# Down projections over 192 rows: chunks of 96 and 96 in place of 128 and 64

## The edit

The 192 rows are taken as two chunks of 96 partitions (`H = I // 2`), each with the full three matmuls of `product`, six matmuls in all where there were five. The weights' low part gets both chunks, the transposes of `hid` write 96 partitions each, `hid` no longer holds 64 columns twice, and the weights arrive in one transfer of 96 partitions by 1,024 values, with one copy on ScalarE and one subtraction on VectorE where there were two of each. The host lays the weights out to fit.

```diff
+    H = I // 2
...
-    sdn = sb("sdn_hi", [P, 2, 2 * D], F32R), sb("sdn_lo", [P, 2, D], F32R)
+    sdn = pair("sdn", [P, 2, 2 * D])
...
-                    sp.dma_start(dn_raw[:, slot, 0:D], dnv[0:P, :]).then_inc(loaded, 16)
-                    sp.dma_start(dn_raw[0:I - P, slot, D:2 * D], dnv[P:I, :]).then_inc(loaded, 16)
+                    sp.dma_start(dn_raw[0:H, slot, :], dnv).then_inc(loaded, 16)
...
-                act.activation(to_dn[0][:, 0:D], dn_raw[:, slot, 0:D], ACT.Copy)
-                act.activation(to_dn[0][0:I - P, D:2 * D], dn_raw[0:I - P, slot, D:2 * D],
-                               ACT.Copy).then_inc(weights_high, 1)
+                act.activation(to_dn[0][0:H, :], dn_raw[0:H, slot, :], ACT.Copy).then_inc(weights_high, 1)
...
-            act.activation(hidT[0][:, q % 2, :], ps_hidT[:, q % 2, 0:HP], ACT.Copy).then_inc(hidT_high, 1)
+            act.activation(hidT[0][0:H, q % 2, :], ps_hidT[0:H, q % 2, 0:HP],
+                           ACT.Copy).then_inc(hidT_high, 1)
...
-                subtract(dve, to_dn[1], dn_raw[:, slot, 0:D], to_dn[0][:, 0:D])
-                last = subtract(dve, to_dn[0][I - P:P, D:2 * D], dn_raw[0:I - P, slot, D:2 * D],
-                                     to_dn[0][0:I - P, D:2 * D])
+                last = subtract(dve, to_dn[1][0:H, :], dn_raw[0:H, slot, :], to_dn[0][0:H, :])
...
-            dve.tensor_tensor(hid[:, q % 2, 0:I], silu[:, q % 2, :], ps_gu[:, q % 2, I:2 * I], ALU.mult)
-            dve.tensor_tensor(hid[:, q % 2, I:HP], silu[:, q % 2, P:I], ps_gu[:, q % 2, I + P:2 * I],
+            dve.tensor_tensor(hid[:, q % 2, :], silu[:, q % 2, :], ps_gu[:, q % 2, I:2 * I],
                               ALU.mult).then_inc(hid_made, 1)
...
-                last = pe.transpose(ps_hidT[:, q % 2, cols(c)], hid[:, q % 2, cols(c)], ident[:, :])
+                last = pe.transpose(ps_hidT[0:H, q % 2, cols(c)], hid[:, q % 2, cols(c, H)], ident[:, :])
...
-            (h_hi, h_lo), (w_hi, w_lo) = [h[:, q % 2, :] for h in hidT], weights(j, q)[1]
-            product(pe, out, (h_hi[:, 0:P], h_lo[:, 0:P]), (w_hi[:, 0:D], w_lo), half != 1, False)
-
-
-            pe.matmul(out, h_hi[:, P:HP], w_hi[:, D:2 * D], start=False, stop=False)
-            last = pe.matmul(out, h_lo[0:I - P, P:HP], w_hi[0:I - P, D:2 * D], start=False, stop=half != 0)
+            w_dn = weights(j, q)[1]
+            for c in range(2):
+                last = product(pe, out, [h[0:H, q % 2, cols(c)] for h in hidT],
+                               [w[0:H, cols(c, D)] for w in w_dn],
+                               half != 1 and c == 0, half != 0 and c == 1)
```

More of the change, by code:

```diff
@@ L883, in experts @@
     sgu = pair("sgu", [P, 2, GU])
-    sdn = sb("sdn_hi", [P, 2, 2 * D], F32R), sb("sdn_lo", [P, 2, D], F32R)
+    sdn = pair("sdn", [P, 2, 2 * D])
     xgT = pair("xgT", [P, 3, D])
-    assert RAW * (GU + 2 * D) + XG * D + 4 * GU + 12 * D <= 12 * C * D + 2 * C * E
+    assert RAW * (GU + 2 * D) + XG * D + 4 * GU + 14 * D <= 14 * C * D + 2 * C * E
     gu = pair("gu", [P, RING, GU])
-    dn = sb("dn_hi", [P, RING, 2 * D], F32R), sb("dn_lo", [P, RING, D], F32R)
+    dn = pair("dn", [P, RING, 2 * D])
     tab = sb("tab", [P, E, 2])
@@ L893, in experts @@
     silu = sb("silu", [P, 2, I])
-    hid = sb("hid", [P, 2, HP])
+    hid = sb("hid", [P, 2, I])
     hidT = pair("hidT", [P, 2, HP])
@@ L1127, in piece @@
             to_gu, to_dn = split_target(kind, n)
-            act.wait_ge(raw_loaded[slot][part], loads * (16 if part < 2 else 32))
+            act.wait_ge(raw_loaded[slot][part], loads * 16)
             if part < 2:
@@ L1240, in low_hidT @@
             dve.wait_ge(hidT_high, hidden_step(j, q) + 1)
-            subtract(dve, hidT[1][:, q % 2, :], ps_hidT[:, q % 2, 0:HP],
-                     hidT[0][:, q % 2, :]).then_inc(hidT_low, 1)
+            subtract(dve, hidT[1][0:H, q % 2, :], ps_hidT[0:H, q % 2, 0:HP],
+                     hidT[0][0:H, q % 2, :]).then_inc(hidT_low, 1)
         def up(j, q):
             dve.wait_ge(silu_ready, hidden_step(j, q) + 1)
-            dve.tensor_tensor(hid[:, q % 2, 0:I], silu[:, q % 2, :], ps_gu[:, q % 2, I:2 * I], ALU.mult)
-            dve.tensor_tensor(hid[:, q % 2, I:HP], silu[:, q % 2, P:I], ps_gu[:, q % 2, I + P:2 * I],
+            dve.tensor_tensor(hid[:, q % 2, :], silu[:, q % 2, :], ps_gu[:, q % 2, I:2 * I],
                               ALU.mult).then_inc(hid_made, 1)
@@ L1488 @@
             axis=1)) for h in range(2)]),
-        "shared_down": np.ascontiguousarray(arr(L0_ffn_shared_down_w).T).reshape(2, I, D),
+        "shared_down": np.ascontiguousarray(
+            arr(L0_ffn_shared_down_w).T.reshape(2, 2, I // 2, D).transpose(0, 2, 1, 3)).reshape(2, I // 2, 2 * D),
         "gate_up": np.ascontiguousarray(
             arr(L0_ffn_gate_up_proj).reshape(E, C, P, 2 * I).transpose(0, 2, 1, 3)).reshape(E, P, C * 2 * I),
-        "down": np.ascontiguousarray(arr(L0_ffn_down_proj)),
+        "down": np.ascontiguousarray(
+            arr(L0_ffn_down_proj).reshape(E, 2, I // 2, D).transpose(0, 2, 1, 3)).reshape(E, I // 2, 2 * D),
     }
```

## The computation

```python
H, I = 512, 192
gx = xp[buf_tok]                                    # (E, CAP, H)
gu = jnp.einsum('ech,ehi->eci', gx, gate_up_proj)   # 512 -> 2 * 192
g, u = jnp.split(gu, 2, axis=-1)
hid = jax.nn.silu(g) * u                            # (E, CAP, 192)
eo = jnp.einsum('eci,eih->ech', hid, down_proj) * buf_w[..., None]
routed = jnp.zeros((T + 1, h), x.dtype).at[buf_tok.reshape(-1)].add(eo.reshape(-1, h))[:T]
shared = jax.nn.silu(xf @ shared_gate_w.T) * (xf @ shared_up_w.T) @ shared_down_w.T
```

## Where the time went without the edit

| | us |
|---|---|
| median of 3 runs | 957.44 |
| profiled execution, its own time | 960.14 |
| span of its trace | 958.1 |
| PE (TensorE matmul) busy | 833.0 (87%) |
| PEld (TensorE weight load) busy | 676.5 (71%) |
| DVE (VectorE) busy | 614.1 (64%) |
| ACT (ScalarE) busy | 459.6 (48%) |
| POOL (GpSimd) busy | 356.0 (37%) |

### Profiler output for the unedited kernel

The page is one execution under the profiler, slowest core; times in us unless marked ns, Lnnn a source line. Parts: engine busy times, 40 slices in busy tenths (PEclk is TensorE's granted clock), DMA queues, the critical chain, the costliest instruction groups (busy, mean ns, idle before and its releaser), DMA issues.

```text
span 958.1 us, 13403 instructions
## 1 busy us (share of the span) xinstructions
PE 833.0 (87%) x4032; PEld 676.5 (71%) x4032; DVE 614.1 (64%) x1299; ACT 459.6 (48%) x847; POOL 356.0 (37%) x290
## 2 busy tenths in 40 slices
PE   4999999699978999679534999999999999999960
PEld 3888877488756878458333778888888888888840
DVE  6346675357646568242670768888888888888820
ACT  4243242233323332220320568788888887888820
POOL 1001104241061311710165335556556656575430
PEclk9999999799998999769766999999999999999985
DMA  6822332123221242000751399999999999999648
GB/s 225 306 84 93 131 127 89 44 88 132 87 89 44 99 165 88 2 0 12 248 182 32 103 279 317 310 320 325 321 316 311 303 329 307 311 298 333 138 60 170
DMA packets 70893, 172.86 MB, mean 180 GB/s; under 512 B 11120, under 2 KB 11504, under 8 KB 67696
## 3 DMA queue, kind: packets, MB, share of 16 engines
q1 hardware_dynamic: 50224, 128.21, 39.4%
q0 software_dynamic: 20624, 44.14, 20.1%
HBM read 142.28 MB, written 38.70 MB: 189 GB/s over the span
## 4 chain that ended last, share of the span: by engine, by line
PE 76%; DVE 8%; another core or an unknown queue 5%; issue 5%; ACT 2%; DMA 1%; SPq 0%; DVEq 0%; POOL 0%; ACTq 0%; POOLq 0%
PE bank L837 10%; PE bank L838 10%; PE bank L839 10%; PE ps_gu L837 7%; PE ps_gu L839 7%; PE ps_gu L838 7%; PE ps_dn L1360 4%; PE ps_hidT L1341 4%; PE ps_xgT L1326 3%; PE ps_dn L837 2%; PE ps_dn L1359 2%; PE ps_dn L839 2%; PE ps_dn L838 2%; PE bank L719 2%
## 5 line engine op out<-in xcount | busy, mean ns | idle before, releaser
L358 POOL DMA_INDIRECT table<-rows,slot x96 | 98.6, 1027 | 143.7 <-DVEq L644 115.9
L1207 DVE TENSOR_TENSOR gu_lo<-gu_raw,gu_hi 128x768 fp32r<-128x768 f32 x128 | 121.7, 951 | 0.3
L1130 ACT ACTIVATE gu_hi<-gu_raw 128x768 fp32r<-128x768 f32 x128 | 106.9, 841 | 0.0
L1090 POOL DMA_INDIRECT xg<-x_rows,idx_all x76 | 87.7, 1154 | 29.9 <-issue 21.3
L1106 POOL DMA_INDIRECT second_sum<-eo,idx_all x38 | 67.9, 1787 | 79.3 <-ACT eo L1195 42.1
L837 PE MATMUL ps_gu<-gu_hi,xgT_hi 128*128 128x384 f32 x256 | 92.2, 360 | 1.3 <-DVE xgT_lo L1207 1.3
L1106 POOL DMA_INDIRECT out_rows<-eo,idx_all x38 | 68.6, 1806 | 61.0 <-ACT eo L1195 48.6
L839 PE MATMUL ps_gu<-gu_hi,xgT_lo 128*128 128x384 f32 x256 | 86.8, 339 | 0.0
L838 PE MATMUL ps_gu<-gu_lo,xgT_hi 128*128 128x384 f32 x256 | 86.7, 339 | 0.0
L387 ACT ACTIVATE qT_hi<-bank 128x512 fp32r<-128x512 f32 x32 | 19.1, 598 | 119.3 <-PE bank L839 119.3
L1246 DVE TENSOR_TENSOR hid<-silu,ps_gu 128x192 f32<-128x192 f32 x96 | 33.9, 353 | 60.8 <-ACT silu L1153 44.8
(11 more groups left out here) (176 smaller groups left out, 2405.0 us busy)
## 6 DMA issues: line engine op xcount, KB each, us to landing
gu_raw<-gate_up_in SPq DMA_DIRECT2D x128, 384.0 KB
dn_raw<-down_in SPq DMA_DIRECT2D x64, 256.0 KB
dn_raw<-down_in SPq DMA_DIRECT2D x64, 128.0 KB
x_rows<-pbuf SPq DMA_DIRECT2D x17, 256.0 KB, 2.1
stage<-wqT_in SPq DMA_DIRECT2D x4, 1024.0 KB, 6.8
stage<-wkT_in SPq DMA_DIRECT2D x4, 1024.0 KB, 4.8
stage<-ctxT_in SPq DMA_DIRECT2D x4, 1024.0 KB, 5.5
stage<-wvT_in SPq DMA_DIRECT2D x4, 1024.0 KB
```

Of the source, the lines that this page charges most:

```text
L358: pool.indirect_dma_start(out=table, out_offset=bass.IndirectOffsetOnAxis(ap=slot[:, i, k:k + 1], axis=0), in_=rows[:, i, k, :], in_offset ...
L1090: pool.indirect_dma_start(out=xg[:, slot, :], out_offset=None, in_=x2_rows, in_offset=rows_index(j, i)).then_inc(gathered[slot], 16)
L1130: act.activation(to_gu[0][:, gu_part(part)], gu_raw[:, slot, gu_part(part)], ACT.Copy).then_inc(weights_high, 1)
L1207: return dve.tensor_tensor(lo, x, hi.bitcast(F32), ALU.subtract)
```

## A guess before measuring

The prediction took TensorE to bound the expert stage: its down projection would fall from 1.73 to 1.62 us a step, saving 0.10 us in each of 96 steps, 10 us, for 948 us, between 943 and 958.

## Measured

Slower: a run takes 1.1% more time than it did.

The change made the kernel slower. It took 970.61 us, the median of 10 runs (964.37 to 979.46), where the kernel before took 958.99 us (10 runs, 954.8 to 961.72); the ratio is 1.0111, with a 95% interval from 1.0081 to 1.0142. The profiled execution took 972.07 us, with a span of 969.6 us.

A forecast was written before the change was run, and what follows sets the result against it.

The forecast's parts named there:

- TensorE bounds the expert stage: Expert stage, 600 to 800 us: TensorE busy 100.00 of every 100 us, so only its own instruction stream counts.
- 96 rows run in the form of 128: Down projection: if 96 rows share the array form of 128, both switches go, an excess of 0.34 us a step.
- The down products and the transposes of `hid`: TensorE's down projection per step: six products at 0.234 us plus 0.22 for transposes, 1.62 us instead of 1.73.
- The saving: TensorE's down projection: 0.10 us saved in each of 96 steps, 10 us in all.
- the term put at nothing: VectorE, ScalarE and DMA queues lose an instruction per weight piece, VectorE gains one per step; beside the path, worth nothing.
- The other side named in the forecast: Down projection: switches stay, a sixth product adds 0.23 us a step, about 980 us; slower by over 1% given 0.15.

## Afterwards

### Why the prediction was wrong

**The main cause.** The change also rewrote how the down weights reach the memory, and that transfer cost more than the products gave. With all of the change but the old transfers (128 partitions by 2 KB, then 64 by 2 KB) the kernel took 942.23 us, 1.7% less than the 958.37 us of the kernel before. With the old products and only the new transfer of 96 partitions by 4 KB it took 975.08 us, 1.7% over that median (2.0% by the ratio of the single runs, with an interval from 1.6 to 2.4). With both, the change as measured, it took 970.61 us beside 958.99, a ratio of 1.0111.

**How it costs.** In the expert stage the 16 DMA engines were full already, a share of 1.06 and 1.05 from 600 to 800 us. Weights, gathered rows and scatter adds share them. With the new transfer the weight queue took 52.9 us of engine time per MB in place of 47.4, and the rate of all traffic from 600 to 900 us fell from 310 to 293 GB/s. No copy of the experts' weights waited for their arrival. The scatter adds landed later (from 600 to 900 us GpSimd's waits for earlier adds went from 30.2 to 81.5 us, and its waits for the results to be added from 59.7 to 13.5), the gathers stand behind them in GpSimd's order, and TensorE, busy 300 of 300 us before, was busy 279. The granted clock, 1.00 (2.4 GHz) from 600 to 900 us before, averaged 0.97 to 0.98 in the three windows in which TensorE had gaps.

**Why that transfer is dear.** It is neither the size of its packets nor how many transfers there are: as two transfers of 96 partitions by 2 KB it left the kernel at 967.09 us, beside 958.37 before. Writing the 96 partitions as 0 to 63 and 64 to 95 took 975.69 us; writing the same bytes to the same 96 partitions as 32 to 95 and 0 to 31 took 943.75 us. With all of the change but the old transfers, moving only the 64 partitions of the second from 0 to 63 to 32 to 95 brought the mean packet of 3 KB from 148 to 133 ns, with the same rows read at the source (one run). In the forms tried, a large transfer that goes mostly to the partitions below 64 was slow and delayed the others, and one that takes as much from both halves was not. The small transfer of 0 to 31, in the fast form, goes to one half as well, and there the mean packet of 3 KB, at 138 ns, stays above the 133 of the even forms. This fits the Trainium skill, "SBUF — State Buffer", section "Door 1: The DMA port swizzle": by it bit 6 of the partition's number chooses between even and odd ports, and 0 to 63 reach 8 of 16 ports; worked out by its formula, 32 to 95 reach all. No run here shows the ports themselves; the two times and the mean packet of 3 KB (166 against 138 ns) are what was measured.

**Step by step.**

- That TensorE bounds the expert stage was right for the kernel before, and stopped being so with the change.
- That 96 rows run in the form of 128, with no drain between, was right. The down products and the transposes of `hid` were forecast at 1.62 us a step and took 1.62, where they had taken 1.73. The whole step went from 4.28 us (17.14 us for four from 702.51 us on, before) to 4.15 (12.44 us for three from 702.47 us on, with the weights written as 32 to 95 and 0 to 31). The Trainium skill, "TensorEngine Tiling (Array Packing)", section "Key Properties", says that a change of tiling mode drains the engine. The trace agrees for 64 rows (0.42 us for a product that takes 0.23 among its like, and 0.37 for two transposes that take 0.22), and shows no such cost for 96.
- The saving was forecast at 10 us. Where the transfer does no harm it is there: from the first to the last scaled result the stretch went from 365.1 to 353.7 us, 11.4 us less, with the weights written as 32 to 95 and 0 to 31. The rows below show it. The medians of that form and of the kernel before are 17 us apart (943.75 and 960.84 us), so the kernel gained 7 us more than the sum has. The stretch shows 1.4 of them; where the rest lies is open.
- The step that failed is the term put at nothing: the DMA queues lose an instruction per weight piece, and this lies beside the path and is worth nothing. It cost about 28 us: 970.61 us beside 942.23 with the old transfers. The step counted instructions and not what one of them does to engines that were full. The DMA share of 1.05 and 1.06 stood in the windows, beside the 100.00 of TensorE; nothing in the sum was drawn from it. The bytes are the same, but they took 12% more engine time per MB with the rest of the weights.
- The other side named in the forecast, 96 rows as a form of their own at 980 us, was not what happened; the kernel was slower for a reason that was not among those considered.

The copies to the output buffer that bound the stretch, with first and last start in us, in the kernel before:

```profile
L1195 ACT ACTIVATE eo<-ps_dn,tab x64: 675/682/691, 560.5 to 919.5; 128x512 f32<-128x512 f32 x64
...
L1195 ACT ACTIVATE eo<-ps_dn x12: 595/595/597, 591.3 to 925.6; 128x512 f32<-128x512 f32 x12
```

In the changed kernel, 936.9 - 551.0 = 385.9 us:

```profile
L1194 ACT ACTIVATE eo<-ps_dn,tab x64: 673/676/690, 551.0 to 930.9; 128x512 f32<-128x512 f32 x64
...
L1194 ACT ACTIVATE eo<-ps_dn x12: 586/586/597, 579.7 to 936.9; 128x512 f32<-128x512 f32 x12
```

With the weights written as 32 to 95 and 0 to 31, 911.1 - 557.4 = 353.7 us:

```profile
L1195 ACT ACTIVATE eo<-ps_dn,tab x64: 675/676/691, 557.4 to 905.0; 128x512 f32<-128x512 f32 x64
...
L1195 ACT ACTIVATE eo<-ps_dn x12: 585/586/597, 586.0 to 911.1; 128x512 f32<-128x512 f32 x12
```

So the transfer's form costs the changed kernel 385.9 - 353.7 = 32.2 us in that stretch. The windows of just these two stretches divide it (stretch, its length, busy us of TensorE and its loads, VectorE, ScalarE and GpSimd, granted clock, DMA share, GB/s), first the changed kernel, then the one with 32 to 95 and 0 to 31:

```profile
551.00:936.90 385.90, 362.73 (x2013) 324.62 (x2011) 285.26 (x426) 283.01 (x500) 224.43 (x144) 0.98 1.02 278
```

```profile
557.40:911.10 353.70, 352.72 (x2012) 320.68 (x2011) 284.50 (x426) 281.68 (x501) 222.20 (x144) 1.00 1.01 303
```

TensorE's idle time is 385.90 - 362.73 = 23.2 us against 1.0, which makes 22.2 of the 32.2 us. The other 10.0 us are longer busy time for the same work, at a granted clock of 0.98 against 1.00: after gathered rows that landed at 625.50 us, and 3.1 us of idle time in the 10.4 before, a product took 0.43 us in place of 0.23. What follows the last copy hardly differs: 958.1 - 925.6 = 32.5 us before, 969.6 - 936.9 = 32.7 with the change, 943.6 - 911.1 = 32.5 in the last. What stays open is the start: the first copy comes at 560.5 us in the profiled run before, between 550.6 and 557.4 in those of the changed products, and at 555.3 with the old products and only the new transfer. So it moves by some microseconds without the change to the products too, and no experiment isolates why.

### What to carry to other kernels

Where the DMA engines are full, price a transfer by the partitions that it reaches at a time, and not by its count of instructions or bytes alone: with the same bytes, 96 partitions from 0 on cost the weight queue more than 128 (52.9 against 43.6 us of engine time per MB), and beside a transfer of 128 partitions 64 in the middle (32 to 95) cost less than 64 at the edge (43.8 against 49.1). When a change to the products also moves the layout, price the new transfer by itself, and follow a full queue to those who share it: here the weights came in time, and gathers and adds paid. The remedy kept the change whole: the same 96 partitions, written as 32 to 95 and then 0 to 31, turned 1.1% slower into 1.8% faster.

### What the runs showed of the hardware that was not expected

- The same bytes in the same places took 975.69 us as partitions 0 to 63 and 64 to 95, and 943.75 us as 32 to 95 and 0 to 31.
- A lopsided transfer slows the packets of transfers that are spread evenly: those of 3 KB, 128 partitions each, took 133 ns beside even ones and 159 to 166 ns beside ones of 96 partitions from 0 on.
- A product of 96 rows and one of 128 follow each other at the pace of equal forms (0.23 us for 512 columns); a product of 64 rows between those of 128 and the two transposes behind it took 0.34 us longer than their like in all (0.42 against 0.23, and 0.37 against 0.22).
